# A fused group norm and attention kernel: the pass of the maximum tiles moves behind the first value product of each round

## The diff under test

In the body of a round the call of `weigh` that belongs to the first score is moved ahead of the waits and the calls of `max_pass`. The order on TensorE becomes score, weigh, max pass, tile, score, weigh, tile. The waits that stood with the max pass (`var_eps_done`, `gmean_copied`, and those within `max_pass`) move with it. No other engine's program is changed.

```diff
                 for r in range(KT):
                     score(b, p, 2 * r, start)
+                    if r > 0:
+                        weigh(b, p, 2 * r - 2, vpar)
+                    elif not start:
+                        weigh(before[0], before[1], STEPS - 2, before[2])
                     if p == 1 and r == 0 and not last:
                         pe.wait_ge(var_eps_done, b + 2)
                     if r < KT - 1 and has_next:
                         max_pass(g + 1, p + 1, r + 1)
                     if norm and r == KT - 1:
                         pe.wait_ge(gmean_copied, b + 2)
                     if r == KT - 1 and has_second:
                         max_pass(g + 2, p, 0)
-                    if r > 0:
-                        weigh(b, p, 2 * r - 2, vpar)
-                    elif not start:
-                        weigh(before[0], before[1], STEPS - 2, before[2])
                     tile(b, p, r, 0, first, last)
                     score(b, p, 2 * r + 1, start)
```

## The program it belongs to

```python
xn = group_norm(xf, gamma, beta)                       # 32 groups
qkv = einsum('oc,bct->bot', w_qkv, xn) + b_qkv
q, k = q * scale, k * scale                            # per head: 64 x 1024
w = softmax(einsum('bct,bcs->bts', q, k))
h = einsum('bts,bcs->bct', w, v)
return xn + einsum('oc,bct->bot', w_proj, h) + b_proj
```

## The kernel as it stood

| | before |
|---|---|
| median of 3 runs | 3408.35 us |
| profiled execution, its own time | 3406.94 us |
| its span | 3405.2 us |
| granted clock of TensorE | 0.999 |
| PE busy | 3316.6 us (97%) |
| DVE busy | 2628.2 us (77%) |
| ACT busy | 2453.5 us (72%) |
| POOL busy | 1527.5 us (45%) |
| share of PE in the chain that ended last | 93% |

### One profiled run, no edit

One profiled execution on the slowest core, in us unless ns is written; L12 is line 12 of the kernel. 1 busy time (PEld: TensorE's weight loads), 2 busy tenths in 40 slices (PEclk: granted clock), 3 DMA queues, 4 the chain that ended last, 5 costly groups with the idle time before them and its releaser, 6 DMA issues.

```text
span 3405.2 us, 86257 instructions
## 1 busy us (share of the span) xinstructions
PE 3316.6 (97%) x37040; PEld 1776.8 (52%) x37040; DVE 2628.2 (77%) x2277; ACT 2453.5 (72%) x2761; POOL 1527.5 (45%) x1019
## 2 busy tenths in 40 slices
PE   5999999999999999999999999999999999999998
PEld 2455555555555555555555555555555555555554
DVE  6878778787787877878778787877878778787775
ACT  2777777777777777777777777777777777777776
POOL 2443535336363453635436254353533636345452
PEclk9999999999999999999999999999999999999999
DMA  2222332232322413213223132233223232241221
GB/s 93 66 54 73 79 81 61 60 84 68 88 62 53 109 45 85 77 40 107 63 72 82 51 88 62 74 79 77 65 60 84 67 88 62 53 109 46 60 77 49
DMA packets 249790, 242.87 MB, mean 71 GB/s; under 512 B 159296, under 2 KB 159296, under 8 KB 249408
## 3 DMA queue, kind: packets, MB, share of 16 engines
q1 hardware_dynamic: 249408, 237.36, 27.1%
HBM read 69.22 MB, written 33.55 MB: 30 GB/s over the span
## 4 chain that ended last, share of the span: by engine, by line
PE 93%; ACT 2%; issue 2%; DVE 1%; DMA 0%; POOL 0%; SPq 0%; ACTq 0%; DVEq 0%; POOLq 0%
PE sc L880 13%; PE sc L881 12%; PE proj L788 12%; PE proj L790 12%; PE proj L789 12%; PE o_acc L896 8%; PE side L859 8%; PE o_acc L904 7%; PE o_acc L898 7%; ACT p L514 1%; ACT ph L521 1%; PE sc L788 1%; PE sc L790 1%; PE sc L789 1%; ACT vh L498 1%
## 5 line engine op out<-in xcount | busy, mean ns | idle before, releaser
L514 ACT ACTIVATE p<-sc 128x1024 f32<-128x1024 f32 x1024 | 1047.9, 1023 | 836.2 <-PE sc L881 823.9
L378 POOL TENSOR_TENSOR pl<-p,ph 128x1024 f16<-128x1024 f32 x252 | 538.7, 2138 | 1571.3 <-ACT ph L521 1434.8
L645 DVE TENSOR_REDUCE max_all<-side 128x2 f32<-128x2048 f32 x512 | 1169.6, 2284 | 67.8 <-PE side L859 67.6
L521 ACT ACTIVATE ph<-p 128x1024 f16<-128x1024 f32 x1024 | 1082.4, 1057 | 24.4
L662 DVE TENSOR_TENSOR pl<-p,ph 128x1024 f16<-128x1024 f32 x772 | 1022.3, 1324 | 19.8 <-ACT ph L521 19.8
L880 PE MATMUL sc<-q_cross,k_cross 128*128 128x512 f16 x2048 | 777.4, 380 | 15.5 <-ACT p L514 13.9
L881 PE MATMUL sc<-q_main,k_main 65*128 65x512 f16 x2048 | 779.2, 380 | 0.0
L896 PEld LDWEIGHTS o_acc<-vh,ph 128*128 128x128 f16 x8192 | 542.8, 98 | 277.0 <-issue 211.6
L896 PE MATMUL o_acc<-vh,ph 128*128 128x65 f16 x8192 | 634.0, 194 | 0.5 <-ACT ph L521 0.5
L898 PE MATMUL o_acc<-vl,ph 128*128 128x64 f16 x8192 | 628.5, 193 | 0.0
L898 PEld LDWEIGHTS o_acc<-vl,ph 128*128 128x128 f16 x8192 | 531.2, 98 | 62.7
(11 more groups left out here) (107 smaller groups left out, 3379.2 us busy)
## 6 DMA issues: line engine op xcount, KB each, us to landing
x_sb<-x SPq DMA_DIRECT2D x64, 512.0 KB, 5.6
stage<-x SPq DMA_DIRECT2D x120, 256.0 KB, 5.0
y<-stage SPq DMA_DIRECT2D x120, 256.0 KB, 2.0
q_cross<-nat_h SPq DMA_DIRECT2D x128, 128.0 KB, 2.3
q_cross<-nat_l SPq DMA_DIRECT2D x128, 128.0 KB, 2.3
k_cross<-nat_l SPq DMA_DIRECT2D x128, 128.0 KB, 2.4
k_cross<-nat_h SPq DMA_DIRECT2D x128, 128.0 KB, 2.3
q_main<-nat_h SPq DMA_DIRECT2D x128, 128.0 KB, 2.4
```

The costliest lines, as they stand in the source:

```text
L514: nc.scalar.activation(p32[:, s % 2, :, :], sc[:, :, :], ACT.Exp, scale=1.0 / MS).then_inc(exp_done, 1)
L521: nc.scalar.activation(ph[:, s % RING, :, :], p32[:, s % 2, :, :], ACT.Copy).then_inc(ph_done, 1)
L645: nc.vector.tensor_reduce(max_all[:, :, n], side[:, :, :, :].rearrange("p h k t -> p h (k t)"), axis=AX.X, op=ALU.max).then_inc(max_reduce ...
```

## Forecast, written ahead of the run

TensorE, busy for 97% of the span, was taken to bound the kernel. 30 rounds times 0.73 us of value product filling the stall gave 22 us, all else free: 3386 us, between 3376 and 3404.

## On the chip

The edit saved 0.64% of the run time.

| | before | after |
|---|---|---|
| median of 6 runs | 3408.17 us | 3385.92 us (3385.21 to 3387.44) |
| ratio | | 0.9936, 95% interval 0.9926 to 0.9946 |
| span of the profiled execution | 3405.2 us | 3385.4 us |
| PE busy | 3316.6 us (97%) | 3318.1 us (98%) |
| chain that ended last, share of PE | 93% | 96% |

First come lines of its page and of its waits over the whole span. They answer to the earlier trace rows: the columns of a wait are us in total, times and the longest.

A forecast was written before the change was run, and what follows sets the result against it.

The forecast's parts named there:

- Sizing the stall by starts: Round 7, last score matmul to max pass: 1.21 us against 0.31 ordinarily, so 0.90 us of stall, 27 us over 30 rounds.
- What the move leaves of the stall: Round 7: with the 0.73 us value product in front, the scaled row comes only about 0.17 us too late.
- VectorE's later reduction costs nothing: Rounds where VectorE already waits for the max pass: its reduction starts up to 0.7 us later, absorbed at 77% busy.
- The two switches of the array cost the same: Every round: switches between full and half array remain two, their cost taken as unchanged.
- asks for its operands 0.6 us earlier: Value product moved ahead: no cost expected, as its operands were finished a microsecond or more before.
- The strongest counter-case: Switching from short value matmuls costs 0.1 us more in about 510 rounds: 51 us against 22, 3437 us; slower given 0.07.

## Looking back

### Why the prediction came out right

The prediction was 3386 us, the measured median is 3385.92 us. So close a hit is partly luck, as two things left out of the sum nearly cancel: a gain of 2.5 us in round 7 of the other phases and a loss of 3.1 us outside round 7.

**The main cause.** Thirty times, in round 7 of the phases p = 2 and 3 of the first 15 images, TensorE stood still because the max pass waited for VectorE to scale the turned maxima. In the kernel before, the max pass came 1.21 us behind the last score matmul instead of 0.31 us, a stall of 0.90 us. With the value product in front, TensorE does 0.73 us of work in that time. The half round, from one step's exponential to the next, went from 4.43 to 3.70 us, and 30 of them gave 21.7 us in the traces, where the medians fell by 22.2 us. That the stall is the cause was shown from both sides. With the new order in round 7 alone the kernel took 3382.96 us; with the new order everywhere but in round 7 it took 3411.70 us, with the 24.8 us of wait back. With TensorE's order untouched, and VectorE made to scale the maxima ahead of its other work, it took 3379.83 us.

**Sizing the stall by starts: right.** The waits gave 24.8 us for 30 times, 0.83 us each. The prediction did not take this number, but the distance of starts against an ordinary round, 0.90 us. With TensorE's order of before and the scaling put first on VectorE, the whole stall went: these half rounds became shorter by 13.4 us (p = 2) and 13.5 us (p = 3) over 15 each, 0.90 us apiece. The Trainium skill, "Perfetto Trace Analysis", section "Identifying the Most-Contended Engine", says that TensorE's busy share is no good measure of how near it is to its limit, because pipelined instructions look smaller in the trace. This case's page agrees that the share tells little: 97% before, 98% after, and busy time 1.5 us higher in a kernel 22 us faster. The stall, though, was under-read because a matmul is drawn longer here, 0.38 us where the next starts after 0.22.

**What the move leaves of the stall: right.** The prediction said that the scaled row would still come 0.17 us late. The half round of round 7 is 3.70 us against 3.53 us elsewhere. With the row scaled earlier on top of the change, it is 3.53 us too, and the kernel took 3381.47 us, 4.5 us less, where 30 times 0.17 us is 5.1.

**Why only p = 2 and 3.** There the projection tile of round 6 is a tile of v. VectorE's low part of it has to wait for ScalarE's high part (L498, then L625), and the scaling stood behind that low part. In p = 0 and 1 the tile is one of the output, which VectorE adds straight from PSUM.

**Left out, a gain.** In round 7 of p = 1 the stall was there too, but small. In the trace of before the matmuls show it only by their starts:

```profile
1636.16 0.38 PE L881 MATMUL sc<-q_main,k_main 65*128 65x512 f16 x1
...
1636.21 0.27 DVE L652 TENSOR_SCALAR max_row<-side 16x128 f16<-16x128 f32 x1
...
1636.59 0.14 PEld L859 LDWEIGHTS side<-nat_h 64*128 64x128 f16 x4 [0.55 <-issue]
1636.62 0.61 PE L859 MATMUL side<-nat_h 64*128 64x512 f16 x4
```

The distance is 0.46 us instead of 0.31. There is no bracket of idle time on the line of the max pass, as the modelled duration of the matmul before it, 0.38 us, covers most of the gap. The weight load before it has a bracket, but one of 0.55 us named "issue", where an ordinary round has 0.43. These rounds gave another 2.1 us, and round 7 of p = 0 gave 0.4.

**"VectorE's later reduction costs nothing": right in nearly all rounds, wrong in a few.** The prediction argued with VectorE's 77% over the whole span. In rounds with a projection tile it holds: VectorE waits for the max pass 130 us longer, and the half rounds are unchanged to a hundredth. But in phase 2 of the last image the rounds have no tile, score follows score faster, and the late reduction holds up the low part, which ScalarE needs done before it may overwrite `p`. The timeline after shows it:

```profile
3291.74 0.61 PE L859 MATMUL side<-nat_h 64*128 64x512 f16 x4
...
3292.39 2.29 DVE L645 TENSOR_REDUCE max_all<-side 128x2 f32<-128x2048 f32 x1 [1.05 <-PE side L859]
...
3294.66 0.39 PE L880 MATMUL sc<-q_cross,k_cross 128*128 128x512 f16 x1 [0.39 <-ACT p L514]
3294.70 3.16 DVE L662 TENSOR_TENSOR pl<-p,ph 128x1024 f16<-128x1024 f32 x2
...
3295.98 1.02 ACT L514 ACTIVATE p<-sc 128x1024 f32<-128x1024 f32 x1 [0.28 <-DVE pl L662]
```

The reduction of 3292.39 waited 1.05 us for the max pass, against 0.65 in the kernel before. The low part behind it ended later, and the exponential at 3295.98 waited for that. There are nine such places, in that phase and in phase 0 of the first image, where rounds 4 to 6 have no tile either. At eight of them the exponential that comes late waits for a low part. At the ninth, TensorE waits 1.29 instead of 0.79 us for the last reduction before it turns the maxima. The nine cost 3.2 us in the trace; in the medians the full change is 3.0 us above the kernel with the new order in round 7 alone.

**"The two switches of the array cost the same": right.** In an ordinary round before, the last score matmul started at 1506.26 and the tile at 1507.84, 1.58 us. The same stretch after:

```profile
1498.47 0.38 PE L881 MATMUL sc<-q_main,k_main 65*128 65x512 f16 x1
...
1499.16 0.40 PE L904 MATMUL o_acc<-vh,pl 128*128 128x65 f16 x8
...
1499.50 0.61 PE L859 MATMUL side<-nat_h 64*128 64x512 f16 x4
1500.04 0.10 PEld L788 LDWEIGHTS proj<-xh,wq_h 128*128 128x128 f16 x1 [0.42 <-DVE nat_l L619]
```

It is 1.57 us. Coming from a value product, the max pass starts 0.34 us behind the last group (L904), where the tile followed after 0.24 us; coming from a score, it starts after 0.31 us, where the next matmul would after 0.22. Over the some 500 rounds in which the traces show these pairs, the medians are 124 ns from the last value matmul, where the next would follow after 29, and 312 against 218 ns from the last score matmul. The way in costs 95 and 94 ns, and the way out, from the last matmul of the pass to the next, 308 ns in both kernels. The idle time of the weight load after the max pass has only changed its name: before the change it stood at the value product (L896, 211.6 us, 497 times), now at the tile (L788, 142.1 and 64.7 us, 487 times). The "<-DVE nat_l" in the bracket is therefore no wait for VectorE. As for the value product, which asks for its operands 0.6 us earlier, its wait for a low part rose from 0.6 us (once) to 2.0 us (4 times): nearly nothing, as the prediction said. The Trainium skill, "TensorE: Matmul & The Clock Gate", section "The mechanism", says that a weight load runs under a matmul in flight only when their row groups differ. The trace agrees at these switches: the load ahead of the tile starts 0.54 us after the max pass did, 0.42 us after the load before it ended. It does not agree with the "only": between full-array matmuls, which all use the same rows, each load starts with the matmul before it (in an ordinary round before, a load and the matmul ahead of it both at 1507.84). The strongest counter-case, 0.1 us more for each switch and 3437 us in all, had nothing in it: the kernel with the new order in all rounds but round 7 took 3411.70 us.

### What to carry to other kernels

When the bottleneck engine waits in its own order for a result that another engine delivers late, size the wait by the distance of starts against an undisturbed round, then look for work of known length that can stand in front of it; the gain is the smaller of the two (here 0.73 us of work against 0.90 us of stall, and a stall of 0.15 us in p = 1). Look at the producer as well: putting a 0.27 us operation ahead of work that would have waited anyway gave 28.0 us here, against 22.2 for the move on the consumer's side. It cost 0.09 us only where VectorE had another small operation behind it that TensorE waits for (round 7 of p = 0, 1.2 us in all). And make such a move only where the wait is: in seven rounds of eight it brought nothing, and where rounds had no other work to hide a later reduction in, it cost 3 us.

### What the runs showed of the hardware that was not expected

A stall of 0.15 us on TensorE leaves no entry under its releaser in the waits and no bracket on the matmul when it follows a 512-column matmul, since such a matmul is shown as lasting 0.38 us while the next may start 0.22 us after it. The starts show it (0.46 against 0.31 us); on the weight load it is hidden in an idle time called "issue", 0.55 against 0.43 us.

Between full-array matmuls and the half-array max pass, the way in costs 94 ns behind a 512-column score matmul and 95 ns behind the 65-column value matmuls.
